# A decoder layer: the last two tiles of the cross attention one by one, the closing row load replaced by a count, forty empty ScalarE instructions, and the first round's scatters in one row

**Trace summary.** The page is one execution under the profiler, slowest core; times in us unless marked ns, Lnnn a source line. Parts: engine busy times, 40 slices in busy tenths (PEclk is TensorE's granted clock), DMA queues, the critical chain, the costliest instruction groups (busy, mean ns, idle before and its releaser), DMA issues. The chain is left out here.

```text
span 580.8 us, 12816 instructions
## 1 busy us (share of the span) xinstructions
PE 541.6 (93%) x3908; PEld 470.9 (81%) x3908; DVE 363.5 (63%) x1191; ACT 317.5 (55%) x865; POOL 167.1 (29%) x269
## 2 busy tenths in 40 slices
PE   5999999999999999999998999999779999999950
PEld 4889899898998989999897566656469999999950
DVE  3465655656556465655667776787766566766755
ACT  4564554645545455464556877777354545555524
POOL 3511312113121221300346659541641111211122
PEclk9999999999999999999999999999989999999995
DMA  8630300303002030082000000020221554553234
GB/s 267 230 114 18 129 20 18 109 18 127 18 23 104 18 127 0 28 338 87 2 2 1 1 2 4 3 73 2 84 83 38 183 189 181 182 182 116 112 99 146
DMA packets 19974, 50.50 MB, mean 87 GB/s; under 512 B 3072, under 2 KB 9472, under 8 KB 17504
## 3 DMA queue, kind: packets, MB, share of 16 engines
q1 hardware_dynamic: 15536, 31.01, 15.6%
q10 hardware_dynamic: 2448, 13.37, 6.1%
q0 software_dynamic: 1952, 5.65, 2.8%
HBM read 35.85 MB, written 14.11 MB: 86 GB/s over the span
## 5 line engine op out<-in xcount | busy, mean ns | idle before, releaser
L1388 ACT ACTIVATE hT<-bank,b 128x128 f32<-128x128 f32 x152 | 54.1, 368 | 59.3 <-PE bank L996 56.0
L996 PE MATMUL bank<-xgT,w 128*128 128x128 f32 x608 | 73.3, 279 | 0.9 <-issue 0.8
L996 PEld LDWEIGHTS bank<-xgT,w 128*128 128x128 f32 x608 | 71.2, 195 | 1.7 <-issue 1.2
L1131 ACT ACTIVATE Pr<-Sm,nmax 128x128 f32<-128x128 f32 x64 | 25.8, 403 | 70.6 <-DVE nmax L1456 70.5
L1456 DVE CUSTOM_DVE_ANT_0 Sm<-bank,mask 128x128 f32<-128x128 f32 (+1 forms) x128 | 40.7, 355 | 29.2 <-PE bank L701 29.2
L637 PE MATMUL bank<-xT_hi,wqk_hi 128*128 128x512 f32 x124 | 54.1, 436 | 1.2 <-ACT QT L1115 1.2
L1596 DVE TENSOR_REDUCE xnmax<-bank 128x2 f32<-128x512 f32 x64 | 43.5, 688 | 16.2 <-PE bank L860 15.6
L571 POOL DMA_INDIRECT y_rows<-ys,row_i x19 | 19.7, 1034 | 106.6 <-DVE ys L1745 106.6
L639 PE MATMUL bank<-xT_hi,wqk_lo 128*128 128x512 f32 x124 | 49.0, 395 | 0.0
L638 PE MATMUL bank<-xT_lo,wqk_hi 128*128 128x512 f32 x124 | 48.7, 393 | 0.0
L1478 DVE TENSOR_TENSOR z_lo<-bank,z_hi 128x256 fp32r<-128x256 f32 x64 | 27.1, 424 | 30.8 <-ACT z_hi L1124 30.6
(11 more groups left out here) (259 smaller groups left out, 1488.7 us busy)
## 6 DMA issues: line engine op xcount, KB each, us to landing
w<-in_w ACTq DMA_DIRECT2D x12, 1024.0 KB, 6.6
x_slots<-w SPq DMA_DIRECT2D x16, 516.0 KB, 5.0
w_raw<-in_w_attn SPq DMA_DIRECT2D x31, 256.0 KB, 3.5
w<-in_w SPq DMA_DIRECT2D x4, 1024.0 KB, 7.9
xg<-x_slots SPq DMA_DIRECT2D x18, 129.0 KB, 2.1
acc<-in_x SPq DMA_DIRECT2D x1, 1024.0 KB, 9.4
ctxT<-in_ctxT SPq DMA_DIRECT2D x1, 1024.0 KB, 7.2
w_x<-in_w_x SPq DMA_DIRECT2D x1, 1024.0 KB, 8.0
```

The costliest lines, as they stand in the source:

```text
L996: last = mm(ps_h[f % 4][:, 0:P], w1[e % 2][:, c, f * P:(f + 1) * P], xgT[:, c, :], start=c == 0, stop=c == DC - 1)
L1388: A(hT[:, f, :], ps_h[f % 4][:, 0:P], ACT.Gelu_apprx_tanh, bias=b1[:, e, f:f + 1])\
```

**Starting point.**

| what | value |
|---|---|
| time, median of 3 runs | 581.95 us (581.07 to 582.40) |
| time of the profiled execution | 582.87 us |
| span of the profiled execution | 580.8 us |
| PE busy | 541.6 us (93%) |
| DVE, ACT, POOL busy | 363.5, 317.5, 167.1 us |
| mean granted clock of TensorE | 0.984 of full speed |

**Computes.**

```python
x = layernorm(x + attention(x))                 # causal, 16 heads of 128
x = layernorm(x + cross_attention(x, ctx))      # 16 heads of 16, two softmaxes, the second over no rows
x = layernorm(x + moe(x))                       # 8 experts, top 2 per token
# moe: probs = softmax(x @ gate_w + gate_b); the top 2 weights are normalised
#      h = gelu(x @ w1[e] + b1[e]);  y = h @ w2[e] + b2[e];  out = sum of weight * y
```

**Modification.** On PE, `x_scores_t` of the last two items is issued at step 70, ahead of the 15th `x_pv`, in place of steps 71 and 72; on ScalarE their exponentials come together ahead of the 15th `z_evac`. Behind the loop, tiles 6 and 7 are taken one by one: statistics, root, reciprocal, normalisation, transposes (each tile in a bank of its own), copy, gate product. The fillers are placed anew. On DVE the eight `w2_low` instructions are spread: one of expert 0 at step 74 and three at step 79; of expert 1 two behind the normalisation, one behind the selection, one behind `count_tiles`. ScalarE's early call of Sqrt, which loads its function table, moves from step 73 to step 75. Forty empty ScalarE instructions stand in steps 16 to 55, one in each. The wait in the first round's scatter goes. SP's closing load becomes an increment of the semaphore that the load would have raised.

```diff
-            sp.dma_start(xg[:, :], xs_d[0:P, :]).then_inc(s["xg_in"], 16)
+            sp.sem_inc(s["xg_in"], 16)
...
                 for t in range(t0, t1):
-                    if r == 0 and 0 < t and t % 2 == 0:
-                        pool.wait_ge(s["z_evac"], ITEMS // GROUP - 1)
-                        pool.nop(nofuse=True)
                     for k in range(2):
...
-                if 0 <= j < ITEMS:
+                if 0 <= j < ITEMS - 2:
                     x_scores_t(j)
...
                     gate_unit((61, 70).index(i))
+                if j == ITEMS - 3:
+                    x_scores_t(ITEMS - 2)
+                    x_scores_t(ITEMS - 1)
                 if j >= 5 and (j - 5) % GROUP == 0 and j - 5 < ITEMS:
                     x_pv((j - 5) // GROUP)
...
             xo_unit(TT - 1)
-            keep_warm(10, ps_xt[1])
-            x2t_unit(TT // 2 - 1)
+            keep_warm(9, ps_xt[1])
+            pe.wait_ge(s["x2t_evac"], TT // 2 - 2)
+            for t in (TT - 2, TT - 1):
+                pe.wait_ge(s["x2_ready"], t + 1)
+                x2t_tile(t, t).then_inc(s["x2t_done"], 1)
+            keep_warm(1, ps_xt[1])
+            pe.wait_ge(s["x2t_evac"], TT // 2)
+            gate_tile(2, TT - 2)
+            keep_warm(1, ps_xt[1])
+            pe.wait_ge(s["x2t_evac"], TT // 2 + 1)
+            gate_tile(2, TT - 1).then_inc(s["g_done"], 1)
+            keep_warm(8, ps_xt[1])
+            rank_unit(2)
             keep_warm(2, ps_xt[1])
-            gate_unit(2)
-            keep_warm(4, ps_xt[1])
-            rank_unit(2)
             xg_transposes(0)
+            keep_warm(2, ps_xt[1])
             h_products(0, 0, 0, FC)
...
+                if j == ITEMS - 2:
+                    x_exps(ITEMS - 2)
+                    x_exps(ITEMS - 1)
                 if j >= 6 and (j - 6) % GROUP == 0 and j - 6 < ITEMS:
                     z_evac((j - 6) // GROUP)
-                if 0 <= j < ITEMS:
+                if 0 <= j < ITEMS - 2:
                     x_exps(j)
...
-                if i == ITEMS + LAG:
+                if j == ITEMS + 2:
 
                     A(warm[:, :], eps_rms[:, :], ACT.Sqrt)
+                if 16 <= i < 56:
+                    act.nop(nofuse=True)
...
-            norm_root(2, TT - 2, TT)
-            x2t_evac(TT // 2 - 1)
+            norm_root(2, TT - 2, TT - 1)
+            norm_root(3, TT - 1, TT)
+            for t in (TT - 2, TT - 1):
+                act.wait_ge(s["x2t_done"], TT // 2 + t % 2)
+                A(xT1[:, :, t * P:(t + 1) * P],
+                  ps_stack[t % 2][:, t % 2 * D:t % 2 * D + D].rearrange("p (c n) -> p c n", c=DC), ACT.Copy)\
+                    .then_inc(s["x2t_evac"], 1)
...
                 if i == 74:
-                    w2_low(0)
+                    w2_low(0, 0, 2)
                 if i == 79:
-                    w2_low(1, 0, 6)
-            xo_add(TT - 2)
+                    w2_low(0, 2, FC)
+            xo_add(TT - 2, stats_sem="var_ready")
             xo_add(TT - 1, stats_sem="var_ready")
-            chained(inverse(rstd[:, TT - 2:TT], 6))
-            norm_apply(TT - 2, s["x2_ready"])
-            norm_apply(TT - 1, s["x2_ready"])
-            w2_low(1, 6, FC)
+            for t in (TT - 2, TT - 1):
+                chained(inverse(rstd[:, t:t + 1], 6 + t % 2))
+                norm_apply(t, s["x2_ready"])
+            w2_low(1, 0, 4)
             gate_logits(2)
             gate_index(2)
             gate_shift()
             gate_select(2)
+            w2_low(1, 4, 6)
             slots(2)
...
                     count_tiles()
+                    w2_low(1, 6, FC)
```

More of the change, by code:

```diff
@@ L934, in xo_unit, with x2t_tile @@
                 last.then_inc(s["xo_done"], 1)
+            def x2t_tile(t, n):
+                for c in range(DC):
+                    at = (t % 2 * DC + c) * P
+                    last = nc.tensor.transpose(ps_stack[n % 2][:, at:at + P], acc[:, t, c * P:(c + 1) * P], ident[:, :])
+                return last
             def x2t_unit(v):
@@ L941, in x2t_unit, with gate_tile @@
                     pe.wait_ge(s["x2t_evac"], v - 1)
[L942 to L946, removed]
+                x2t_tile(2 * v, v)
+                x2t_tile(2 * v + 1, v).then_inc(s["x2t_done"], 1)
+            def gate_tile(r, t):
+                for c in range(DC):
+                    last = mm(gate_bank(r)[:, t * E * E:(t + 1) * E * E].rearrange("p (a e) -> p a e", e=E),
+                              xT1[:, c, t * P:(t + 1) * P], gate_w[:, c, :].unsqueeze(1).to_broadcast([P, E, E]),
+                              start=c == 0, stop=c == DC - 1)
+                return last
             def gate_unit(r):
@@ L954, in gate_unit @@
                 for t in range(t0, t1):
[L955 to L958, removed]
+                    last = gate_tile(r, t)
                 last.then_inc(s["g_done"], 1)
@@ L1413, in _ @@
             for g in range(TT // 2):
-                norm_root(3 + g, 2 * g, 2 * g + 2)
+                norm_root(4 + g, 2 * g, 2 * g + 2)
                 act.wait_ge(s["factors_ready"], g + 1)
@@ L1891, in factors @@
                 two = slice(2 * g, 2 * g + 2)
-                chained(inverse(rstd[:, two], 7 + g))
+                chained(inverse(rstd[:, two], 8 + g))
                 v.scalar_tensor_tensor(out=shift[:, two], in0=mv[:, two, 0], scalar=-1.0, in1=rstd[:, two],
```

**Estimate beforehand.** TensorE was taken as the bound, busy almost everywhere but waiting or slow in three places. Load 1.8, passage 1.7 and clock 1.6 summed to 5.1 us, taking the median from 581.95 to 576.8, range 575.2 to 579.2.

**After the run.** New time over old: 0.9917, so faster.

| what | before | after |
|---|---|---|
| median of the runs made side by side | 581.96 us (579.22 to 583.70, 8 runs) | 576.01 us (575.74 to 579.73, 8 runs) |
| ratio of the two | | 0.9917, 95% interval 0.9895 to 0.9939 |
| profiled execution | 582.87 us | 575.94 us |
| span | 580.8 us | 574.0 us |
| mean granted clock of TensorE | 0.984 | 0.988 |

A forecast was written before the change was run, and what follows sets the result against it.

The forecast's parts named there:

- the passage: Between cross attention and experts: the first expert tile's transposes start at about 426.2 instead of 427.92, 1.7 us gained.
- The closing load: Last expert tile: with a count instead of the load, transposes follow the products and the second product starts 1.8 us earlier.
- The chain to the gate: End of cross attention: `z_normalise` has one `w_lo` ahead instead of four and starts at about 415.4; 0.7 us gained.
- Tile by tile: Tiles 6 and 7 before the rank: tile 6's steps hide behind tile 7's statistics; 0.9 us gained, rank at 425.3.
- The scatters: POOL's eight scatters: without the wait tile 2's first starts at 410.30, 2.34 us earlier; expert 0's rows at 425.6.
- The clock: First expert tile: fillers keep TensorE's upper clock, products take 3.73 instead of 5.31, 1.6 us; rival, it falls: 578.4, chance 0.12.
- The rival in which POOL is slowed by DVE's `w_lo`: Scatters before the experts: each takes 1.80 us, rows come half a microsecond later than now, time 580.7; chance 0.05.
- The table load: ScalarE after the last `z_evac`: 1.28 us, hidden, cost nothing; rival, the switch also drains and `xz` is 1.0 late: 577.8, chance 0.05.
- The rest of `w_low`: DVE around gate and rank: the other `w_low` instructions stand in waits, cost taken as nothing; uncovered, each would cost 0.62 us.
- the empty instructions: ScalarE, steps 16 to 55: taken as nothing, 2 us into the range; rival, they cost more than all gains, 586.8 at most, chance 0.03.

The follow-up runs named there:

- The experiment: Changed kernel with tiles 6 and 7 taken together again, from statistics to gate product, fillers and all else kept: 577.23 us (4 runs), 1.22 above the changed kernel.
- the scatters alone: Kernel before with only the wait in the first round's scatter taken away: 581.10 us (10 runs), ratio 1.0001 (0.9973 to 1.0028).

**Why the prediction was right.**

The forecast was 576.8, the time 576.01, inside the range. Its mechanism held: three waits of TensorE shortened, and the clock kept. But two terms of the sum were off in opposite directions, and the total came out well partly by luck: about 1 us too much for the load and some 0.9 too little for the passage (1.7 for 2.56) cancel. The sum also took the tiles after the first and the end as unchanged; they gave 0.19 and 0.53.

**The closing load: mis-sized.** The step "starts 1.82 us earlier" describes the profiled execution truly (5.57 against 3.67 there, some 1.9), but a single execution set the price. The reason given was right in kind: in all four profiles with the load the transposes stand 6.4 to 6.8 us behind the issue of `y_lo`. But in that execution `y_lo` went out only 1.24 us ahead of the last tile's products, in the three others 2.21. The closing load is worth 0.66 on the changed kernel and about 1.0, with an interval that includes none, on the one before. A second profile of the same kernel showed 0.40 where the first had 1.82. The forecast's sum stood against the profiled execution and was carried to the median as it was; for a wait on a DMA that other traffic can delay, that step fails.

**The chain to the gate: too small.** "Gain: 0.7" came out as 1.22, because "the two items' scores put ahead of the 15th `x_pv` cost 2 x 0.43" was wrong twice. The four products take 0.51 together, not 0.86: two heads that lie next to each other lie in different halves of the 128 rows (the kernel's `head_rows`), and four products took no longer than the 0.50 of two, so they ran side by side. The Trainium skill (TensorE: Matmul & The Clock Gate, section The mechanism, on packing small matmuls) says that small products at different row positions of the array overlap; the 0.51 agrees. And the last `x_pv` pays nothing for them, since in the old order they stood ahead of it as well; it comes at 412.73 instead of 413.10. The price was taken from a pair elsewhere, though the kernel before has these very four in one row:

```profile
411.33 0.51 PE L881 MATMUL bank<-QS,XK 64*128 64x256 f32 x4
```

**Tile by tile: right in kind, a little small.** 0.9 forecast, 1.16 up to the rank in the profile. The experiment shows 1.16 up to the rank, 0.92 up to the first product, and 1.22 in the median, with nearly half a microsecond of it at the end of the span, of which the forecast had nothing.

**The scatters: right.** First at 410.18 (forecast 410.30), spacing 1.26, the rows there at 425.2 (forecast 425.6; they wait for the twelve scatters of the six tiles of rounds 0 and 1), and as forecast "the chain to the gate now decides": without the wait but with the old chain nothing is gained, with the new chain and the wait 4.0 us are lost. It decides by little, for the rows now land as the fillers behind the rank end. The rival in which POOL is slowed by DVE's `w_lo` did not come: all eight scatters of the row took 0.96 to 1.03.

**The clock: right in size, incomplete in kind.** 1.49 in the profile for 1.6. The forecast treated it as something that falls or holds. By these runs it is a chance in each execution, and the change turns the odds: the kernel before ranges over 6 us, the changed one over 0.3 except for one run in eight (579.73, mean clock 0.978), and such runs appeared with other numbers of empty instructions too (one of six with none, two of six with 160; 4 of 20 in all). Where these runs lose their clock was not profiled and stays open. Against the kernel before in its runs with the clock held (579.7) the change gives 3.7 us; the remaining 1.6 to the median of 581.3 go with the clock. Of the 3.7, 2.56 are the passage and 0.66 the load; the half microsecond left is of the size of the 0.41 at the very end, which comes and goes with the tile-by-tile order, and the 0.19 in the loop, which no run traced to an edit.

**The table load: right.** 1.28 us and the next instruction 0.01 us later. The Trainium skill (ScalarE: Activation LUTs, section What ACT_TABLE_LOAD costs) adds a drain of about the same length; by an estimate from that page's 2.66 us `xz` could not have run before 416.9, and it ran at 416.02. The measurement decides against the rule here.

**The rest of `w_low` and the empty instructions: right at nothing.** DVE's logits waited 0.61 us for TensorE, so the two moved ahead of them are hidden, and the second product (429.97) did not wait for the split behind the last one; no number of empty instructions tried made a difference outside 0.3 us.

**What to carry to other kernels.**

Price a wait on a DMA from at least two executions before it goes into a sum: the same load cost 1.82 and 0.40 us in two profiles of one kernel. Where two chains end close together, as the scatters and the rank did here, a change to one alone can measure as nothing (0 us here); what it is worth beside the other change shows when it is undone with that in place (4.0 us here). Products that nobody reads, put where TensorE would stand idle for a microsecond or two, cost nothing on the path and take away a spread of several microseconds that otherwise hides the gain of other edits.

**What the runs showed of the hardware that was not expected.**

The same program without the twelve fillers ran in 575.74 to 582.44 us, along with a mean granted clock of 0.988 to 0.974, and one execution kept TensorE at its upper level (2.4 GHz) through an idle gap of 1.79 us, while another kernel fell to the lower one (1.2 GHz) behind a gap of 1.86. The closest pair has the same TensorE program, that of the kernel before: busy for 2.01 and 1.93 of 3 us in the two windows of the passage it kept its clock (the profile of the scatters alone), busy for 2.01 and 1.86 it lost it (the second profile of the kernel before). The Trainium skill (TensorE: Matmul & The Clock Gate, section What's actually happening) says that the same kernel may show a different number of slow products from run to run. It tells this of a kernel's start, with a cost below 1% of a typical span; the variation agrees in kind, but here it lies more than 400 us into the span, and the spread is 1.2% (6.7 of 575.7).

A packet of instructions (0.02 MB) that moved between a row store's issue and its landing went with a wait 0.4 to 0.94 us longer for that store, in three of fourteen profiles; in the other eleven the wait was 2.05 or 2.06 us. And an instruction packet in the last 2.1 us went with an end some 0.45 us longer, in five profiles of fourteen. In both, the cause is argued from the coincidence.

Empty ScalarE instructions, 160 of them and four to a step, left the instructions around them overlapping as forty did.
